# A retention and quantised FFN kernel: order of the prologue, and the down product one step later

## What was changed

The SyncE queue starts loads in another order: x, context and tables of tile 1 stand ahead of the causal mask and the second half of the gate weights, and the down weights come last. In the prologue GpSimd rotates a tile's k ahead of the norm terms of earlier tiles. The application of the norms (first norm for tiles 2 and 3, second for tiles 0 and 1) and the rounding of x for tiles 0 and 1 stand on ScalarE instead of VectorE. The two engines' sums, roundings and signs are interleaved in another order with the attention work. The down product of tile t runs in step t+3 instead of t+2, with a third buffer for the transposed h and a seventh for x2; and the sums, roundings and signs of the down matrix are placed in steps 0 to 3 instead of the end of the prologue and steps 0 to 2.

```diff
 WPARTS = 4
-X2 = 6
+X2 = 7
+DLAG = 3
...
-    for s in range(first, NT + 2):
+    for s in range(first, NT + DLAG):
         one(Tile(s))
...
         wd = stage_up[:, 0:2 * INNER].bitcast(bf16).rearrange("p (k n) -> p k n", k=KB)
-        hqT = stage_up[:, 2 * INNER:3 * INNER].bitcast(bf16).rearrange("p (b k n) -> p b k n", b=2, k=KB)
+        hqT = stage_up[:, 2 * INNER:2 * INNER + 3 * INNER // 2].bitcast(bf16).rearrange("p (b k n) -> p b k n", b=DLAG, k=KB)
         stage_down = sb("stage_down", [P, 3 * INNER])
...
         hfloor = sb("hfloor", [P, 1])
-        hstep = sb("hstep", [P, 1])
+        hstep = sb("hstep", [P, 4])
         hinv = sb("hinv", [P, 1])
...
                 wait(sp, hq_done, t.times(1, 1))
-                wait(sp, down_done, t.times(1, -1))
-                sp.dma_start_transpose(hqT[:, t.k % 2, :, :], hq[:, :]).then_inc(hqT_landed, 16)
+                wait(sp, down_done, t.times(1, 1 - DLAG))
+                if t.k == DLAG - 1:
+                    sp.wait_ge(w_ready, WPARTS * (DOWN + 1))
+                sp.dma_start_transpose(hqT[:, t.k % DLAG, :, :], hq[:, :]).then_inc(hqT_landed, 16)
...
             def step(s):
-                n, t = s + LAG, s - 2
+                n, t = s + LAG, s - DLAG
                 if s.k == 0:
...
             load_tables_of(first[0])
+            load_x(first[1])
+            load_ctx(first[1])
             load_weight(GATE, (1,))
-            load_x(first[1])
+            load_tables_of(first[1])
             sp.dma_start(causal_sb[:, :, :], causal.rearrange("p (b n) -> p b n", b=2)).then_inc(causal_loaded, 16)
             load_weight(GATE, (2, 3))
-            load_ctx(first[1])
-            load_tables_of(first[1])
-            load_weight(UP, (0, 1))
             load_x(first[2])
...
             load_tables_of(first[2])
-            load_weight(UP, (2, 3))
-            load_weight(DOWN, range(WPARTS - 1))
+            load_weight(UP, range(WPARTS))
             load_x(first[3])
...
             load_tables_of(first[3])
+            load_weight(DOWN, range(WPARTS - 1))
             steps(step, -LAG - 1)
...
-            norm1(Tile(0))
-            steps(step, -LAG - 1)
+            def prepare():
+                norm1(Tile(0))
+                rotate_k(Tile(0))
+                norm1(Tile(1))
+                rotate_k(Tile(1))
+                rotate_q(Tile(1))
+                norm1(Tile(2))
+                norm2(Tile(0))
+                rotate_k(Tile(2))
+                rotate_q(Tile(2))
+                norm1(Tile(3))
+                rotate_k(Tile(3))
+                norm2(Tile(1))
+                rotate_q(Tile(3))
+                norm1(Tile(4))
+                norm2(Tile(2))
+
+            prepare()
+            steps(step)
...
                     act.wait_ge(w_ready, WPARTS * (UP + 1))
-                    junk = stage_up[:, 2 * WCOL:2 * WCOL + WCOL // 2]
+                    junk = stage_up[:, 2 * WCOL + WCOL // 2:3 * WCOL]
                 else:
...
                 copy_attn(Tile(0))
-                for q in range(WPARTS):
-                    sign_weight(GATE, q)
+                ln1_apply(Tile(2))
+                sign_weight(GATE, 0)
                 copy_qk(Tile(1))
-                for q in (2, 3):
-                    sum_weight(UP, q)
+                sign_weight(GATE, 1)
+                ln2_apply(Tile(0))
+                sign_weight(GATE, 2)
+                sum_weight(UP, 2)
                 copy_attn(Tile(1))
-                sign_weight(UP, 0)
+                sign_weight(GATE, 3)
+                round_x(Tile(0))
                 convert_x(Tile(0))
                 copy_qk(Tile(2))
-                for q in (1, 2, 3):
+                sum_weight(UP, 3)
+                ln1_apply(Tile(3))
+                ln2_apply(Tile(1))
+                sign_weight(UP, 0)
+                copy_attn(Tile(2))
+                round_x(Tile(1))
+                convert_x(Tile(1))
+                sign_weight(UP, 1)
+                copy_qk(Tile(3))
+                for q in (2, 3):
                     sign_weight(UP, q)
-                copy_attn(Tile(2))
-                convert_x(Tile(1))
-                sum_weight(DOWN, 0)
-                copy_qk(Tile(3))
...
                 if s.k == 0:
-                    sum_weight(DOWN, 1)
-                if s.k == 2:
+                    sum_weight(DOWN, 0)
+                if s.k == 1:
+                    sum_weight(DOWN, 2)
+                if s.k == 3:
                     sign_weight(DOWN, 2)
...
                 if s.k == 0:
-                    sum_weight(DOWN, 2)
+                    sum_weight(DOWN, 1)
+                if s.k == 1:
                     sum_weight(DOWN, 3)
-                if s.k == 1:
+                if s.k == 2:
                     sign_weight(DOWN, 0)
...
                 wait(dve, pmax_done, t.times(2, 2))
-                v.tensor_scalar(hstep[:, :], pmax[:, 1:2], sgu[:, slot, 1:2], hfloor[:, :],
+                v.tensor_scalar(hstep[:, slot:slot + 1], pmax[:, 1:2], sgu[:, slot, 1:2], hfloor[:, :],
                                 ALU.mult, ALU.max).then_inc(hstep_done, 1)
                 wait(dve, hstep_done, t.times(1, 1))
-                v.reciprocal(hinv[:, :], hstep[:, :]).then_inc(hinv_done, 1)
+                v.reciprocal(hinv[:, :], hstep[:, slot:slot + 1]).then_inc(hinv_done, 1)
                 wait(dve, hinv_done, t.times(1, 1))
...
                     dve.wait_ge(w_small, 4 * DOWN + 3)
-                v.tensor_scalar(so[:, t.k % 4:t.k % 4 + 1], hstep[:, :], wdq[:, DOWN:DOWN + 1], None,
+                v.tensor_scalar(so[:, t.k % 4:t.k % 4 + 1], hstep[:, t.k % 4:t.k % 4 + 1], wdq[:, DOWN:DOWN + 1], None,
                                 ALU.mult).then_inc(so_done, 1)
...
                 attention(Tile(0))
+                update_state(Tile(0))
+                ln1(Tile(2))
                 scale_weight(GATE)
-                for q in (0, 1, 2):
+                round_weight(GATE, 0)
+                after_attention(Tile(0))
+                for q in (1, 2):
                     round_weight(GATE, q)
-                after_attention(Tile(0))
+                attention(Tile(1))
                 round_weight(GATE, 3)
-                update_state(Tile(0))
+                scale_x(Tile(0))
                 for q in (0, 1):
                     sum_weight(UP, q)
-                ln1(Tile(2))
-                ln1_apply(Tile(2))
-                attention(Tile(1))
+                update_state(Tile(1))
+                ln1(Tile(3))
+                after_attention(Tile(1))
+                attention(Tile(2))
                 scale_weight(UP)
...
                     round_weight(UP, q)
-                quantise_x(Tile(0))
+                scale_x(Tile(1))
                 scales(Tile(0))
-                update_state(Tile(1))
-                after_attention(Tile(1))
                 for q in (2, 3):
                     round_weight(UP, q)
-                ln1(Tile(3))
-                ln1_apply(Tile(3))
-                attention(Tile(2))
-                quantise_x(Tile(1))
                 update_state(Tile(2))
...
                     ln1_aggregate(n + 2)
-                if s.k == 1:
+                if s.k == 2:
                     scale_weight(DOWN)
                     scale_y(Tile(0))
+                    scale_y(Tile(1))
+                if s.k == 3:
+                    round_weight(DOWN, 3)
                 if n.exists():
...
                     update_state(n)
-                if s.k == 1:
+                if s.k == 2:
                     round_weight(DOWN, 0)
...
                     residual(n)
-                if (s - 2).exists():
-                    finish(s - 2)
+                if (s - DLAG).exists():
+                    finish(s - DLAG)
                 if n.exists():
...
                     ln2_wait(n)
-                if s.exists() and s.k > 0:
+                if s.exists() and s.k > 1:
                     scale_y(s)
...
                     ln2_aggregate(n)
-                if s.k == 1:
+                if s.k == 2:
                     round_weight(DOWN, 2)
-                    round_weight(DOWN, 3)
...
                 wait(pe, x2_done, n.times(1, 0))
-                if n.k == LAG + 1:
+                if n.k == LAG + 2:
                     pe.wait_ge(w_small, 4 * DOWN + 1)
-                if (n - LAG - 3).exists():
-                    wait(pe, y_done, n.times(1, -LAG - 2))
+                if (n - LAG - DLAG - 1).exists():
+                    wait(pe, y_done, n.times(1, -LAG - DLAG))
                 for half in range(2):
...
-                if (t + 2 + LAG).exists():
-                    wait(pe, attn_copied, t.times(1, LAG + 3))
+                if (t + DLAG + LAG).exists():
+                    wait(pe, attn_copied, t.times(1, LAG + DLAG + 1))
                 wait(pe, y_done, t.times(1, 0))
                 for k in range(KB):
```

(12 more changed lines are left out.)

## The computation

```python
def retention_forward(Q, K, V):          # 16 heads of 32
    q = _xpos(split(Q, HEAD), downscale=False)   # rotation by position
    k = _xpos(split(K, HEAD), downscale=True)
    v = split(V, HEAD)
    scores = jnp.einsum('bhsd,bhtd->bhst', q, k) * D[None]   # causal decay mask
    return jnp.einsum('bhst,bhtd->bhsd', scores, v)   # heads joined again

def _weight_quant(w):
    scale = 1.0 / jnp.clip(jnp.mean(jnp.abs(w)), 1e-05)
    return jnp.clip(jnp.round(w * scale), -1.0, 1.0) / scale

def _act_quant(x):
    scale = 127.0 / jnp.clip(jnp.max(jnp.abs(x), axis=-1, keepdims=True), 1e-05)
    return jnp.clip(jnp.round(x * scale), -128.0, 127.0) / scale

def _bitlinear(x, w):
    return jnp.einsum('bsi,oi->bso', _act_quant(x), _weight_quant(w))

x = x + retention_forward(_layernorm(x), ctx, ctx)
n = _layernorm(x)
h = jax.nn.silu(_bitlinear(n, w_gate)) * _bitlinear(n, w_up)   # 512 -> 2048
x = x + _bitlinear(h, w_down)                                  # 2048 -> 512
```

## Where the time went without the edit

| | before |
|---|---|
| median of 3 runs, us | 1012.09 (1011.41 to 1012.1) |
| the profiled execution's own time, us | 1012.48 |
| its span, us | 1010.7 |
| TensorE (PE) busy, us | 945.7 (94%) |
| VectorE (DVE) busy, us | 810.1 (80%) |
| ScalarE (ACT) busy, us | 673.6 (67%) |
| GpSimd (POOL) busy, us | 640.5 (63%) |
| PE busy from 0 to 60 us, us | 22.3 |
| PE busy from 60 to 115 us, us | 41.7 |
| PE busy from 130 to 950 us, us | 813.5 |
| PE busy in the last 26 us, us | 18.4 |

### Its profile

The page is one execution under the profiler, slowest core; times in us unless marked ns, Lnnn a source line. Parts: engine busy times, 40 slices in busy tenths (PEclk is TensorE's granted clock), DMA queues, the critical chain, the costliest instruction groups (busy, mean ns, idle before and its releaser), DMA issues.

```text
span 1010.7 us, 35348 instructions
## 1 busy us (share of the span) xinstructions
PE 945.7 (94%) x15110; PEld 528.7 (52%) x15110; DVE 810.1 (80%) x1430; ACT 673.6 (67%) x666; POOL 640.5 (63%) x1031
## 2 busy tenths in 40 slices
PE   2467899999999999999999999999999999999997
PEld 2344455555555555555555555555555555555542
DVE  4968888888888887788888888888888888887773
ACT  4669766676677667667766766676667667765763
POOL 4775766776676667567666766676677667666300
PEclk9999999999999999999999999999999999999999
DMA  9922335534453443344343444434543465343332
GB/s 349 332 80 75 80 96 116 95 93 105 116 87 96 110 109 98 85 115 93 88 114 96 97 101 116 96 93 104 116 95 86 111 115 97 85 112 64 70 74 83
DMA packets 211564, 109.77 MB, mean 109 GB/s; under 512 B 173392, under 2 KB 191824, under 8 KB 210384
## 3 DMA queue, kind: packets, MB, share of 16 engines
q1 hardware_dynamic: 211408, 107.52, 43.7%
HBM read 48.76 MB, written 16.78 MB: 65 GB/s over the span
## 4 chain that ended last, share of the span: by engine, by line
PE 87%; DVE 2%; issue 1%; ACT 1%; DMA 0%; POOL 0%; DVEq 0%; ACTq 0%; POOLq 0%
PE gu_ps L945 22%; PE at_ps L959 21%; PE gu_ps L931 21%; PE at_ps L847 6%; PE at_ps L894 3%; PE at_ps L919 3%; PE at_ps L817 3%; PE at_ps L821 3%; PE at_ps L863 2%; PE at_ps L872 2%; PE gu_ps L886 1%; ACT ffn L451 0%; DMA stage_up<-ffn 0%; DVE pmax L633 0%; DVE ffn L627 0%
## 5 line engine op out<-in xcount | busy, mean ns | idle before, releaser
L401 ACT ACTIVATE qkT<-at_ps 128x1024 f32<-128x1024 f32 x64 | 65.5, 1023 | 277.2 <-PE at_ps L821 277.2
L945 PE MATMUL gu_ps<-wgu,xqT 128*128 128x512 bf16 x1024 | 243.0, 380 | 3.6 <-issue 0.5
L931 PE MATMUL gu_ps<-wgu,xqT 128*128 128x512 bf16 x1024 | 243.7, 381 | 0.0
L959 PE MATMUL at_ps<-stage_up 128*128 128x512 bf16 x1024 | 233.2, 381 | 4.0 <-DMA stage_up<-ffn 3.0
L577 DVE TENSOR_TENSOR sm<-at_ps,causal_sb 128x1024 f32<-128x1024 f32 x128 | 150.7, 1218 | 76.2 <-PE at_ps L847 76.2
L627 DVE TENSOR_TENSOR ffn<-gu_ps,ffn 128x1024 f32<-128x1024 f32 x128 | 156.0, 1219 | 54.9 <-PE gu_ps L945 53.3
L344 POOL TENSOR_TENSOR ve<-mv,eps 128x1 f32<-128x1 f32 x64 | 13.5, 211 | 273.8 <-DVE mv L605 273.8
L959 PEld LDWEIGHTS at_ps<-stage_up 128*128 128x128 bf16 x1024 | 100.4, 98 | 113.3 <-issue 3.7
L931 PEld LDWEIGHTS gu_ps<-wgu,xqT 128*128 128x128 bf16 x1024 | 100.5, 98 | 108.2 <-issue 1.7
L633 DVE TENSOR_REDUCE pmax<-ffn 128x1 f32<-128x1024 f32 x128 | 155.3, 1213 | 2.3
L945 PEld LDWEIGHTS gu_ps<-wgu,xqT 128*128 128x128 bf16 x1024 | 90.5, 97 | 112.5 <-issue 16.6
(11 more groups left out here) (90 smaller groups left out, 1356.2 us busy)
## 6 DMA issues: line engine op xcount, KB each, us to landing
x_sb<-in_x SPq DMA_DIRECT2D x64, 256.0 KB, 2.7
out<-ffn SPq DMA_DIRECT2D x64, 256.0 KB, 2.5
c_sb<-in_ctx SPq DMA_DIRECT2D x64, 128.0 KB, 2.6
c_sb<-in_ctx SPq DMA_DIRECT2D x128, 64.0 KB, 2.4
ffn<-in_w_gate_t SPq DMA_DIRECT2D x4, 1024.0 KB, 8.9
stage_up<-in_w_up_t SPq DMA_DIRECT2D x4, 1024.0 KB, 13.6
stage_down<-in_w_down_t SPq DMA_DIRECT2D x3, 1024.0 KB, 16.0
tab<-in_tables SPq DMA_DIRECT2D x8, 256.0 KB, 10.8
```

The costliest lines, as they stand in the source:

```text
L931: last = mm(gu_ps[:, 0, 512 * c:512 * (c + 1)], xqT[:, t.k % 4, k, :], wg[:, k, 1024 * half + 512 * c:1024 * half + 512 * (c + 1)], start= ...
L945: last = mm(gu_ps[:, 1, 512 * c:512 * (c + 1)], xqT[:, t.k % 4, k, :], wu[:, k, 1024 * half + 512 * c:1024 * half + 512 * (c + 1)], start= ...
L959: last = mm(dn_ps, hqT[:, t.k % 2, k, :], wd[:, k, :], start=(k == 0), stop=(k == KB - 1))
```

## Measured

Run time went down by 0.68%.

The changed kernel takes 1004.85 us (median of 4 runs, 1003.61 to 1005.87) against 1012.1 us (4 runs, 1011.41 to 1012.9): a ratio of 0.9932, 95% interval 0.9919 to 0.9945. It is 7.25 us faster; 1003 us was forecast, with a range of 997 to 1009.

What follows compares the result with a forecast made beforehand. TensorE, 94% busy once the pipeline is full, was taken as the bound, so only idle time at the two ends could be won: 1012.1 - 8.5 (start) - 1.5 (ramp) + 1 (end) = 1003.1 us, range 997 to 1009.

Steps and rivals of the forecast that it cites:

- The early start: Prologue: earlier tables end TensorE's 6.34 us wait for tile 1's q; first gate product at 58 instead of 66.39, 8.5 us gained.
- the two gains overlap: Prologue: tile 1's scores about 8 us sooner and VectorE's about 4 us handed over overlap, as GpSimd's later rotations await statistics.
- The norms on ScalarE: Prologue: VectorE hands four layer-norm applications and two roundings, 1.26 us each, to ScalarE, about 4 us.
- The ramp: Steps 0 to 3: spread preparation and one down product fewer win some 2 us, step 3 gives 1 back; 1.5 us net.
- the full rate: Main loop: TensorE-bound step of about 14.4 us; steps 0 to 2 would take 43 us against 49.5 measured before.
- The end: After the last gate product: the postponed down product costs about 2.5 us, a faster last product returns about 1.5; 1 us lost.

Runs made afterwards that it cites:

- The down part alone: Kernel before with its prologue kept, down product three steps behind and its matrix prepared in steps 0 to 3: 1012.37 us, ratio 1.001.

## Afterwards

### Why the prediction was right, and for which wrong reason

**The main cause.** The kernel gains because GpSimd, which must make seven rotations before the first gate product, stands idle for much less time between them. From the end of tile 1's norm terms (16.5 us in both kernels) to the end of the seventh rotation it was idle for 12.9 us before and 3.6 us after, and worked 1.5 us longer after; the rotation ended 7.8 us sooner, at 56.8 instead of 64.6 us, and the first gate product came 7.7 us sooner. What does it is that VectorE takes tile 2's norm statistics at 24.8 us, ahead of the rounding of the gate matrix, instead of at 36.5 us, and tile 3's at 42.5 instead of 53.3 us, together with an order of loads that has x of tile 2 there by then. The numbers: with that one load put behind half of the up weights GpSimd stood idle again (7.54 us in one piece) and the kernel took 1013.2 us instead of 1004.85, the gain gone; with the new order of loads alone in the kernel before it took 1012.32 us, no gain; with the new prologue alone (loads and orders of work, the down product as before) it took 1007.45 us against 1012.1. The loads and the order of work are thus shown to be needed together. That the place of the statistics is what counts in the new order of work is read from the waits: no run moved the statistics alone, and of the other moves only the norms were tried by themselves.

**The early start: size near (7.7 us measured, 8.4 to 8.5 forecast), cause wrong, so in part luck.** The forecast argued that tile 1's tables were the limit: load them sooner, the 6.34 us wait of TensorE goes, and tile 1's scores come 8 us sooner. The step that failed is "GpSimd's later rotations still wait for VectorE's statistics in program order, so the two gains overlap": it took those waits as fixed and counted the start of tile 1 as the gain. The waits for the statistics were 9.4 us in the kernel before (1.2, 4.0 and 4.2), and removing the tables' wait alone only turned the second of them into one of 12.5 us. Tile 1's q came 7.9 us sooner, as forecast, both in the changed kernel and nearly so (7.5 us) with the new loads alone, where it was worth nothing. And not all of it was the wait: 4.5 us were, and 3.5 us came from tile 1's two rotations, which took 8.2 instead of 11.6 us once VectorE no longer rounded the gate matrix beside them. Tile 1's scores came 5.0 us sooner, not 8: TensorE took the q 1.5 us after it was ready, behind its own transposes of tile 0's attention, and the copy of q and k then stood 1.5 us behind a sign-taking on ScalarE. The forecast also has GpSimd standing from 14.06 to 20.95 us; it made four small norm terms in that time and was idle for the tables 4.48 us.

An in-order engine passes a late load on to all that stands behind it. With x of tile 2 late, VectorE stood 7.23 us at its statistics, although the total of the gate matrix was ready at 25 us and the rounding that stands behind the statistics needed nothing from another engine. The Trainium skill, "PSUM — Partial Sum Buffer", section "Engine vs sequencer instructions", says that the queues of ScalarE, VectorE and GpSimd are strictly first in, first out; by that rule, the trace agrees.

**The norms on ScalarE.** The forecast had VectorE hand over about 4 us of its work, and gave that no sum of its own. The six operations took 5.1 us of VectorE's time in the kernel before. With them back on VectorE the kernel took 1008.84 us, 4.0 us more than the changed kernel; that this equals the 4 us forecast is chance, since one is an engine's busy time and the other the kernel's. They act less through the first gate product (1.1 us) than through the readiness of the up matrix (3.0 us over steps 0 to 3).

**The ramp: net right, terms far too small.** The ramp is the stretch of the first steps, in which the down matrix is prepared. Forecast were 2 us won in steps 0 to 2 and 1 us lost in step 3. Measured: steps 0 to 2 from 49.4 to 41.5 us, step 3 from 14.7 to 20.7, a net of 1.9 us. That the net came out near is luck: the terms were 7.9 won and 6.0 lost. The forecast had set the 49.5 us that steps 0 to 2 took against 43 us for three steps "at the full rate", as what was left to win. That was the mis-sized term: the full rate holds a down product of 3.6 us in each step, and the changed kernel has none in steps 0 to 2. The step that finishes the down matrix (its last rounding and signs) and makes the first down product takes 20.7 to 21.8 us in every kernel that was run; with the lag of three it is step 3 and not step 2.

**The two parts need each other.** The down part alone changed nothing (1012.37 us), the new prologue alone gave 4.7 us, both gave 7.25. With the lag of two, steps 0 to 3 take 64.1 and 64.3 us after a late start (66.4 and 67.5) and 68.3 us after an early one (58.7): an early start runs into the preparation of the down matrix. After the early start step 0 took 18.7 us with its four sums on ScalarE (one ahead of the first silu, three within the step), against 13.2 us in the changed kernel, where two of them stand in step 1. In the kernel before the first of the four ran at 61.3 us, when ScalarE had time to spare ahead of the late gate product, and step 0 took 16.2 us. With the lag of three, steps 0 to 3 took 61.9 to 62.2 us after starts at 58.7, 63.8, 66.1 and 66.3 us (65.2 with the norms back on VectorE), and the early start is kept.

**The end: right.** Forecast was 1 us lost; from the last gate product to the end of the last down product it is 20.88 us instead of 19.95. The postponed product fills waits: TensorE stands 0.99 us ahead of each of the last three products, and all run in 3.61 us, where the last one before took 5.31 after a wait of 2.97. That slow last product is not certain either: in the kernel before with only its loads reordered it took 3.63 us after the same wait, and the end lasted 18.3 us, 2.6 less than after the change. So the 1 us lost holds where the last product before is slow. The granted clock of the last 11 us was 0.84 before, 0.95 in that run, and 1.00 in the last 17 us after.

**What stays open.** The stretch from step 5 to the last gate product should be alike in all runs. It is 841.4 to 842.5 us in the three kernels with the lag of two, and 842.4, 843.6, 844.4, 844.9 and 845.7 us in the five with the lag of three. The difference is a few stalls of TensorE of 0.5 to 1.6 us each between 150 and 970 us, within the products with the state or ahead of the up product behind them: three or four in each kernel with the lag of two, together 2.9 to 3.5 us, and five to seven in each with the lag of three, together 4.6 to 7.4 us. Without them the stretch is 838 to 839 us in all eight. One of the stalls in each kernel with the lag of three is put down to ScalarE's copy of the attention output, in the changed kernel this one:

```profile
917.96 1.67 PE L976 MATMUL gu_ps<-wgu,xqT 128*128 128x512 bf16 x7 [1.28 <-ACT oT L425]
```

The others wait for nothing that the profile shows, so what causes them is open. The medians agree that the lag costs something there. Start, ramp and end of the changed kernel add up to 8.7 us won, and the median is 7.25 us better; the down part alone should have won 1.3 us by its ramp and end, and its median is 0.2 us worse; on top of the new prologue it shortens the ramp by 6.2 us and costs 0.9 at the end, and the median is 2.6 us better. Each time that is 1.4 to 2.6 us short of the sum. That the tables of tile 1 are worth anything beside x of tile 2 wasn't tried either.

### What to carry to other kernels

When an engine has a long row of serial pieces to make before the main loop can start, list all its waits in that stretch, not the first one only: removing the first by an earlier load gave nothing, since the next producer in line then became the wait. Take a short statistic that another engine needs ahead of long bulk work, and load its input before that bulk's data; one load of 256 KB in the wrong place cost 8.4 us here. And an earlier start is kept only if the work placed in the first steps can keep up, so that prologue and first steps have to be moved together.

### What was not expected of the hardware

Tile 3's q rotation, the last piece of GpSimd ahead of the first gate product, took 7.95 us in the changed kernel and 3.97 us before. (A rotation is two products with the tables and two operations that join halves.) The timeline of the changed kernel, VectorE and GpSimd:

```profile
48.69 3.39 DVE L719 TENSOR_SCALAR stage_up<-stage_up,winv 128x2048 f32<-128x2048 f32 x2
...
48.85 2.14 POOL L357 TENSOR_TENSOR qr<-xn,tab 128x512 f32<-128x512 f32 x1
...
50.95 2.14 POOL L358 TENSOR_TENSOR qtmp<-xn,tab 128x512 f32<-128x512 f32 x1
...
53.04 3.06 DVE L719 TENSOR_SCALAR stage_up<-stage_up,winv 128x2048 f32<-128x2048 f32 x2
53.17 1.84 POOL L360 TENSOR_TENSOR qr<-qr,qtmp 128x256 f32<-128x256 f32 x1
54.98 1.82 POOL L361 TENSOR_TENSOR qr<-qr,qtmp 128x256 f32<-128x256 f32 x1
```

The products took 2.14 us against 1.16 undisturbed, the halves 1.84 against 0.85, while VectorE rounded parts of the up matrix; VectorE lost too, 3.39 and 3.06 us for two parts, against 2.45 us for two parts when GpSimd was nearly idle. So this rotation was 4 us longer than before. TensorE waited 3.18 us for it, so at most about 3 us of the start hang on it. The kernel before had met the same thing elsewhere: tile 1's two rotations took 11.6 us beside the rounding of the gate matrix, and 8.2 us in the changed kernel without it. The Trainium skill, "SBUF — State Buffer", section "SBUF: two separate sides", states that VectorE and GpSimd share one pair of SBUF ports, and that a GpSimd operation, or a VectorE operation in a two-port performance mode, takes it as an exclusive lock for its whole length, the other being blocked. By that rule, the trace agrees: each GpSimd operation is longer by about 1 us, near the 1.25 us of one rounding. That the rounding runs in such a mode no view says; its 1.25 us for 2048 elements of a partition, against 2.23 us for a sum over as many, fits it. No run moved the roundings away from this rotation, so what it would give in time is open.
